# A four-block attention kernel: the gates' sigmoid by a tangent on ScalarE instead of VectorE's reciprocal, a copy made a subtraction, and new orders

**Profile.** How to read it: one execution, slowest core, us unless ns; L and a number is a source line. 1 busy time by engine, 2 the same in 40 slices (tenths; PEclk the granted TensorE clock), 3 DMA queues, 4 the chain that set the end, 5 groups by cost and what they waited for, 6 DMA issues and landing times. The chain is left out here.

```text
span 4138.4 us, 119122 instructions
## 1 busy us (share of the span) xinstructions
PE 3703.7 (89%) x45824; PEld 2658.9 (64%) x45824; DVE 3290.0 (79%) x7238; ACT 2310.4 (56%) x5089; POOL 1311.2 (32%) x1898
## 2 busy tenths in 40 slices
PE   4788999999999999999999999999999999999986
PEld 3456666666676666666666667666667666666654
DVE  3588888888888888888888888888888888888763
ACT  0345565555565555566555556555556555556653
POOL 2432333332333332333332233333233333233210
PEclk9999999999999999999999999999999999999997
DMA  2223233333223333323333223333322333332321
GB/s 68 64 65 77 59 80 85 84 86 78 70 67 84 85 85 78 73 63 85 85 86 84 70 64 80 85 84 86 78 70 67 84 85 85 78 73 64 85 73 43
DMA packets 226039, 315.09 MB, mean 76 GB/s; under 512 B 141814, under 2 KB 150888, under 8 KB 225372
## 3 DMA queue, kind: packets, MB, share of 16 engines
q1 hardware_dynamic: 225628, 308.59, 30.6%
HBM read 159.63 MB, written 6.55 MB: 40 GB/s over the span
## 5 line engine op out<-in xcount | busy, mean ns | idle before, releaser
L1841 ACT ACTIVATE prob<-unit 128x400 f32<-128x400 f32 x3072 | 1424.3, 502 | 886.2 <-PE unit L1529 780.6
L2033 DVE TENSOR_REDUCE mx<-rowmax 128x1 f32<-128x481 f32 (+3 forms) x2496 | 1548.6, 648 | 251.7 <-PE rowmax L1498 243.7
L1529 PE MATMUL unit<-q_stack,k_stack 128*128 128x200 bf16 x6144 | 919.4, 259 | 128.2 <-PEq L2360 123.8
L1498 PE MATMUL rowmax<-khi,q_rows 128*128 128x481 bf16 (+3 forms) x2496 | 878.7, 386 | 77.2 <-DVE mx L2033 74.0
L1529 PEld LDWEIGHTS unit<-q_stack,k_stack 128*128 128x128 bf16 x6144 | 541.4, 101 | 459.3 <-issue 240.7
L1540 PE MATMUL pv_acc<-prob,v_aug 128*9 128x100 f32 x24576 | 721.5, 254 | 13.0 <-ACT prob L1841 12.4
L1540 PEld LDWEIGHTS pv_acc<-prob,v_aug 128*9 128x9 f32 x24576 | 490.1, 91 | 265.9 <-issue 158.8
L1498 PEld LDWEIGHTS rowmax<-khi,q_rows 128*128 128x128 bf16 (+1 forms) x2496 | 248.4, 105 | 272.3 <-DVE mx L2033 133.3
L2281 POOL TENSOR_TENSOR kf<-kf,khi 128x481 f32<-128x481 f32 (+1 forms) x192 | 213.3, 1111 | 470.9 <-ACT kf L1809 466.3
L2269 POOL TENSOR_TENSOR stat_cross<-stat_cross,minus_half 100x1 f32<-100x1 f32 x96 | 53.1, 553 | 641.3 <-DVE stat_cross L1969 641.3
L2285 POOL TENSOR_TENSOR klo<-kf,kmid 128x481 bf16<-128x481 f32 (+1 forms) x192 | 212.1, 1105 | 15.4
(11 more groups left out here) (190 smaller groups left out, 6234.5 us busy)
## 6 DMA issues: line engine op xcount, KB each, us to landing
ctxT<-in_ctxT SPq DMA_DIRECT2D x160, 722.0 KB, 5.4
k_stack<-khi SPq DMA_DIRECT2D x1536, 45.1 KB, 2.1
k_stack<-kmid SPq DMA_DIRECT2D x1024, 45.1 KB, 2.1
k_stack<-klo SPq DMA_DIRECT2D x512, 45.1 KB, 2.1
ctxN<-in_ctx_main SPq DMA_DIRECT2D x32, 704.0 KB
q_stack<-q_parts SPq DMA_DIRECT2D x768, 12.5 KB
q_stack<-mrow SPq DMA_DIRECT2D x128, 0.8 KB
x<-in_x SPq DMA_DIRECT2D x32, 50.0 KB
```

The lines of the kernel that those rows point to most:

```text
L1498: mm(rowmax[0:w, n % 2, 0:cw], flat[:, t * P:t * P + w], kpart[L, "hi"][:, at:at + cw], start=True, stop=True).then_inc(sem(f"max{L}_score ...
L1529: last = mm(unit[:, u % 2, i * 2 * T:(i + 1) * 2 * T], k_stack[:, p, at:at + P], qs[:, 2 * p * T:2 * (p + 1) * T], start=True, stop=True)
L1841: nc.scalar.activation(prob[u % PROBS][:], unit[:, u % 2, 0:GROUP * T], ACT.Exp, scale=scale).then_inc(sem(f"prob{L}"), 1)
L2033: v.tensor_reduce(mx[L][0:w, t, s:s + 1], rowmax[0:w, n % 2, 0:K_CUTS[s][1]], AX.X, ALU.max).then_inc(sem(f"max{L}_read"), 1)
```

**Starting point.**

| what | before |
| --- | --- |
| median time | 4142.92 us |
| profiled execution: time, span | 4142.89 us, 4138.4 us |
| PE / DVE / ACT / POOL busy, share of span | 89% / 79% / 56% / 32% |
| mean granted TensorE clock | 0.937 |
| exponential of the block 0 gate, ACT, 32 of them | 446 ns, first at 95.4 us, last at 3809.8 us |
| exponential of the block 2 gate, ACT, 32 of them | 528 ns |
| table loads on ACT in the whole run | 1, of 1283 ns |
| cast that makes the middle query part, DVE, 64 of them | shortest 211 ns, median 1656, longest 2756 |
| GpSimd's product for the first attention's query rows, 32 of them | 2938 ns |
| last multiplication of the gates, DVE | 575 ns (128x400), 470 ns (114x300) |

**Computes.**

```python
# block 0, x is (32, 100, 128)
h = rms_norm(x, ff_norm_w) @ ff_w1 + ff_b1
a, g = jnp.split(h, 2, axis=-1)
x = x + jax.nn.silu(g) * a @ ff_w2 + ff_b2            # silu(g) = g * sigmoid(g)
...
# block 2
h = x @ Wff1 + bff1
lin, gelu = jnp.split(h, 2, axis=-1)
h = lin * (gelu * jax.nn.sigmoid(1.702 * gelu))
return h @ Wff2 + bff2
...
# every attention: softmax(q k^T * scale) v; block 3 is attention over the context alone, no heads
```

**Change tried.** In both gates ACT computes a tanh where it computed an exponential, and DVE does two fused instructions where it did a multiplication, an addition, a reciprocal and a multiplication. The middle part of the query split is written by a second subtraction instead of by a cast of the first one's result. The table `PLACES` has new numbers in nearly every row of every kind of iteration; on DVE in the loop 137 of 154 steps stand at another position, by up to 18 positions, on PE 270 of 297, by up to 44.

```diff
-  nc.scalar.activation(egate[0:FF0, 0:FF0_TILES, :], gate[0:FF0, 0:FF0_TILES, :], ACT.Exp, scale=-1.0).then_inc(sem("eg0"), 1)
+  nc.scalar.activation(egate[0:FF0, 0:FF0_TILES, :], gate[0:FF0, 0:FF0_TILES, :], ACT.Tanh, scale=0.5).then_inc(sem("eg0"), 1)
...
-  nc.scalar.activation(egate[:], gate[:], ACT.Exp, scale=-GELU).then_inc(sem("eg2"), 1)
+  nc.scalar.activation(egate[:], gate[:], ACT.Tanh, scale=0.5 * GELU).then_inc(sem("eg2"), 1)
...
   link(v.tensor_tensor(qr[:], qf[:], qpart["hi"][:], ALU.subtract))
-  v.tensor_copy(qpart["mid"][:], qr[:]).then_inc(sem(f"q{L}_mid"), 1)
+  v.tensor_tensor(qpart["mid"][:], qf[:], qpart["hi"][:], ALU.subtract).then_inc(sem(f"q{L}_mid"), 1)
   dve.wait_ge(*nth(f"q{L}_mid", 1))
   v.tensor_tensor(qpart["lo"][:], qr[:], qpart["mid"][:], ALU.subtract).then_inc(sem(f"q{L}_lo"), 1)
...
-  v.tensor_tensor(hid[0:m, 0:tiles, :], hid[0:m, 0:tiles, :], g, ALU.mult)
+  v.scalar_tensor_tensor(hid[0:m, 0:tiles, :], hid[0:m, 0:tiles, :], 0.5, g, ALU.mult, ALU.mult
+                         ).then_inc(sem("gated" + tag), 1)
   yield tick + 4
   dve.wait_ge(*nth("eg" + tag, 1))
-  link(v.tensor_scalar(e, e, 1.0, None, ALU.add))
-  link(v.reciprocal(e, e))
-  v.tensor_tensor(hid[0:m, 0:tiles, :], hid[0:m, 0:tiles, :], e, ALU.mult).then_inc(sem("hid" + tag), 1)
+  dve.wait_ge(*nth("gated" + tag, 1))
+  v.scalar_tensor_tensor(hid[0:m, 0:tiles, :], e, 1.0, hid[0:m, 0:tiles, :], ALU.add, ALU.mult
+                         ).then_inc(sem("hid" + tag), 1)
...
 PLACES, "loop", "scalar", "local":
   [2, 29, 31, 34.5, 36.5, 38.5, 40.5, 41, 43, 45, 47, 49, 51, 68],
-  [7.709, 43.988, 45.886, 53.757, 56.225, 58.291, 60.358, 62.024, 64.753, 67.656, 69.804, 71.544,
-   73.201, 98.472]),
+  [6.929, 45.61, 47.889, 53.042, 55.314, 57.393, 59.666, 61.366, 64.76, 67.203, 69.352, 71.194,
+   72.973, 92.706]),
...
```

More of the change, by code:

```diff
@@ L132 @@
                  29.391, 31.203, 32.996, 34.79, 36.918, 38.962, 41.911, 43.181, 44.451, 45.721, 47.283, 48.844,
-                 52.63, 53.335, 54.787, 59.637]),
+                 52.63, 53.335, 54.787, 57.243]),
         },
@@ L146 @@
                  24.805, 26.803, 32.279, 34.072, 35.442, 36.2, 37.486, 38.244, 39.529, 41.43, 50.895, 51.259,
-                 52.382, 53.001, 54.244, 55.696, 56.745, 60.581]),
+                 52.382, 53.001, 54.244, 55.696, 56.745, 58.187]),
         },
@@ L165 @@
                 [77.7, 89.1, 100.5, 111.9],
-                [22.716, 29.916, 37.717, 44.916]),
+                [20.67, 27.87, 35.07, 42.27]),
             "maxima1": (
                 [19.85, 32, 44.15, 56.3],
-                [37.117, 52.117, 53.092, 60.917]),
+                [49.47, 50.07, 52.227, 59.469]),
         },
@@ L173 @@
                 [0.1, 1.2, 45, 47, 49, 52, 54, 56],
-                [0, 0.675, 7.457, 9.746, 12.032, 15.237, 17.527, 19.816]),
+                [0, 0.675, 7.457, 9.746, 12.032, 15.237, 17.729, 19.816]),
             "local": (
@@ L192 @@
                 [0.6, 46, 48, 50, 53, 55, 57],
-                [0.371, 8.548, 10.836, 13.121, 16.6, 18.889, 21.178]),
+                [0.371, 8.548, 10.836, 13.121, 16.6, 19.091, 21.178]),
             "local": (
                 [2, 29, 31, 34.5, 36.5, 38.5, 40.5, 41, 43, 45, 47, 49, 51, 68],
-                [6.857, 32.154, 33.966, 38.226, 40.139, 42.205, 44.271, 44.831, 46.101, 47.371, 48.641, 50.244,
-                 51.806, 60.161]),
+                [6.857, 32.54, 34.352, 38.612, 40.524, 42.59, 44.656, 45.216, 46.659, 48.044, 49.314, 50.941,
+                 52.547, 60.663]),
         },
@@ L201 @@
                 [1.8, 58.5],
-                [1.19, 2.434]),
+                [1.19, 2.49]),
             "local": (
@@ L220 @@
                 [6, 47, 49, 51],
-                [1.758, 9.746, 13.202, 19.725]),
+                [1.758, 9.746, 13.202, 17.678]),
             "local": (
                 [3, 5.5, 8, 14, 16, 18, 20, 22, 24, 26, 28, 33.8, 35.8, 37.2, 37.8, 39.2, 39.8, 41.2, 42.5, 60],
[2 rows of a table removed]
[2 rows of a table added]
         },
@@ L234 @@
                 [0.2, 5, 50],
-                [1.2, 4.336, 44.775]),
+                [1.2, 4.817, 63.549]),
             "cross1": (
                 [14, 98],
-                [9.05, 85.901]),
+                [8.922, 83.775]),
             "stacks1": (
                 [77.7, 89.1, 100.5, 111.9],
-                [22.6, 29.8, 37, 51.975]),
+                [33.549, 40.749, 47.949, 55.749]),
             "maxima1": (
                 [19.85, 32, 44.15, 56.3],
-                [59.175, 59.775, 71.443, 84.59]),
+                [55.149, 62.949, 71.553, 79.524]),
         },
@@ L288 @@
                  45.35, 50, 66, 69, 72, 73.8, 75.6, 77.4, 78.2, 79.7, 81.2, 82.7, 87],
[5 rows of a table removed]
[5 rows of a table added]
             "prep1": (
                 [0.6, 46, 48, 50, 53, 55, 57],
[1 row of a table removed]
[1 row of a table added]
             "local": (
                 [2, 29, 31, 34.5, 36.5, 38.5, 40.5, 41, 43, 45, 47, 49, 51, 68],
-                [7.281, 32.146, 34.141, 38.784, 40.681, 42.718, 45.256, 45.816, 47.259, 49.233, 50.503, 52.065,
-                 53.626, 74.763]),
+                [7.152, 30.291, 32.317, 36.577, 40.694, 41.736, 44.616, 46.138, 47.408, 48.678, 49.978, 51.756,
+                 53.811, 81.347]),
             "keys2": (
                 [98.7, 100.7, 102.7],
-                [48.125, 54.536, 58.633]),
+                [62.344, 64.899, 67.311]),
         },
@@ L330 @@
                 [3, 5.5, 8, 14, 16, 18, 20, 22, 24, 26, 28, 33.8, 35.8, 37.2, 37.8, 39.2, 39.8, 41.2, 42.5, 60],
-                [3.299, 9.05, 10.437, 16.794, 18.201, 22.51, 23.918, 25.325, 26.879, 28.877, 30.875, 37.631, 39.529,
-                 40.562, 41.595, 42.628, 43.661, 44.694, 46.769, 58.813]),
[2 rows of a table added]
             "prep1": (
                 [6, 47, 49, 51],
-                [4.336, 10.987, 13.893, 19.609]),
[4 rows of a table added]
             "keys2": (
                 [99.5, 101.5, 103.5],
[L338 to L341, removed]
[1 row of a table added]
         },
@@ L348 @@
                 [0]),
+            "stacks2": (
+                [7, 12.5, 24, 30, 35.5, 47],
+                [1.2, 8.4, 16.8, 24, 27, 41.577]),
+            "cross1": (
+                [14, 98],
+                [15.6, 105.136]),
+            "maxima2": (
+                [22.55, 36.5, 50.45, 64.4],
+                [16.2, 34.2, 39.974, 66.158]),
             "prep1": (
                 [0.2, 5, 50],
[L351 to L360, removed]
+                [24.6, 25.2, 48.777]),
             "stacks1": (
                 [77.7, 89.1, 100.5, 111.9],
-                [60.47, 73.83, 85.323, 94.964]),
+                [58.958, 69.117, 81.835, 92.768]),
             "maxima1": (
                 [19.85, 32, 44.15, 56.3],
-                [67.67, 81.03, 92.523, 102.164]),
+                [76.317, 80.714, 91.581, 103.232]),
         },
@@ L490 @@
                  39.65, 41, 42.35, 43.7, 44.375, 45.05, 46.4, 47.75, 49.1, 50.45, 51.8, 56.525],
[8 rows of a table removed]
[4 rows of a table added]
         },
         "gpsimd": {
+            "local": (
[3 rows of a table added]
             "prep1": (
                 [6, 47, 49, 51],
-                [3.044, 11.462, 14.368, 28.965]),
-            "local": (
[3 rows of a table removed]
[1 row of a table added]
             "cross1": (
                 [58, 61, 91],
[1 row of a table removed]
[1 row of a table added]
             "keys2": (
                 [99.5, 101.5, 103.5],
[1 row of a table removed]
[1 row of a table added]
         },
@@ L522 @@
                 [0.3, 37],
-                [1.2, 61.584]),
+                [1.2, 72.815]),
+            "prep1": (
+                [0.2, 5, 50],
+                [3, 10.8, 53.461]),
             "stacks2": (
                 [7, 12.5, 24, 30, 35.5, 47],
-                [3, 10.8, 18.6, 32.536, 33.136, 47.184]),
+                [3.6, 12.6, 20.4, 33.571, 34.171, 46.261]),
+            "maxima2": (
+                [22.55, 36.5, 50.45, 64.4],
+                [19.8, 27.6, 42.297, 77.755]),
             "cross1": (
                 [14, 98],
-                [10.2, 113.915]),
-            "prep1": (
-                [0.2, 5, 50],
-                [18, 26.4, 54.384]),
-            "maxima2": (
-                [22.55, 36.5, 50.45, 64.4],
-                [25.8, 40.336, 45.516, 72.487]),
+                [28.2, 112.353]),
             "stacks1": (
                 [77.7, 89.1, 100.5, 111.9],
-                [65.287, 79.333, 91.743, 104.52]),
+                [65.615, 78.955, 88.821, 100.945]),
             "maxima1": (
                 [19.85, 32, 44.15, 56.3],
-                [75.284, 86.533, 98.942, 111.72]),
+                [74.885, 86.155, 99.529, 108.145]),
         },
@@ L558 @@
                  45.45, 47, 48.55, 50.1, 50.41, 51.65, 53.2, 54.75, 56.3, 57.85, 59.4, 60.95, 62.5, 64.05, 64.36],
[7 rows of a table removed]
```

(78 more changed lines are left out.)

**After the run.** Run time went up by 1.1%.

The change makes the kernel slower: 4190.02 us (median of 4 runs, 4186.15 to 4191.65) against 4142.51 us before, a ratio of 1.0108 (95% interval 1.0094 to 1.0122). I had forecast 4086 us and a range of 4030 to 4132.

The account below looks back on a forecast made before the run. The prediction held that no one engine bounds the loop by itself, with PE at 92% of an iteration. It summed 45 us from the loop and about 12 us from fill and drain to 57 us, giving 4086 us, range 4030 to 4132.

Parts of the forecast that it names:

- The rival: Whole kernel: the new orders fit the chip worse than the old, by a few us per iteration; no chance of its own.
- a fifth of DVE's saving: Loop: about a fifth of the time taken off DVE shortens the iteration, 1.6 us in each of 28, or 45 us.
- DVE's saving: DVE, gates and query split: it loses about 7.7 us of work per batch, 247 us in all.
- the 5.3 us of reciprocal and addition: DVE, both gates: reciprocals and additions go, 5.3 us per batch, as fused instructions replace two multiplications of the same size.
- The 2.4 us per batch of the query split: DVE, middle query part: a subtraction isn't held up beside GpSimd's product as the cast is; two save 2.4 us per batch.
- "About 12 us" from fill and drain: Fill and drain iterations: the chain through the gates is bare there, so the change gives about 12 us more.
- The table load: ACT, gates: tanh needs another function table, four loads of 1.28 us per batch, 164 us; about 4170 us, chance 1 in 20.

**Why the prediction was wrong.**

**The main cause.** The new orders put work behind the score work, at the end of each loop iteration. There the last two value pieces of the first attention (the matmuls that make its values, with ACT's copies of them) run last, one after the other through one PSUM bank, at half TensorE clock: 2.0 us each, with a wait of 0.78 us between them, where before they took 1.1 us at full clock. The mean iteration went from 122.85 to 125.06 us: 1.2 us shorter up to the self-attention's 32 small products, where the score work has run out, and 3.4 us longer behind their start. With the last key piece of the second attention alone moved back among the score units the kernel took 4201.7 us, and with the middle value piece moved back too it took 4141.1 us. So moving that one piece gave 60.6 us, more than the whole loss of 47.5. The kernel before with the two value pieces and the key piece put last took 4349.8 us.

**As the traces read, most of this cost came by way of the clock.** In the kernel before, the granted clock of TensorE falls to half 8.5 us behind the start of the small products. In one of three iterations of the full change it falls at the same point, and that iteration takes 122.3 us, less than before: its end part is 1.7 us longer, the rest 2.2 us shorter. In the other two the clock falls 2.0 and 3.2 us behind that start, and they take 125.7 and 127.4 us; the whole net loss is in them. With the key piece alone moved back, an iteration takes 126.3 us where the clock falls 2.4 us behind the start, but 123.2 where it falls 4.2 us behind it, and that is what an iteration takes with the value piece moved back too (123.5 us in the mean). That the late piece brings the loss is shown by moving it; that it does so mostly through a clock that is at half for longer is read from iterations of two traces, and no run kept the clock up with the pieces left last.

**The step that failed: the new orders had no term in the sum.** The prediction named them only as a rival, "by a few us per iteration", and gave faster a chance of 0.84. The rival is what came, 2.2 us per iteration. The diff shows its ground without a run: in the loop the last two places of the first attention's value pieces on PE went from 101.2 and 107.9 to 112.0 and 113.9, the largest there. With the new arithmetic in both, the new orders cost 63.4 us (4190.0 against 4126.7), and with the old arithmetic in both 281 us (4424.8 against 4143.7).

**A second step failed: a fifth of DVE's saving was to arrive in the loop, 1.6 us of each of 28 iterations.** With the new arithmetic alone, in the old orders, the iteration is 122.87 us against 122.85. Nothing arrives, though DVE is busy for 5 us less in it. Up to the start of the small products PE is busy for 105.1 of 107.9 us, and behind it a chain of dependent steps runs, which with DVE busy for 8.4 us in it instead of 10.0 is as long as before (15.1 us). That holds for the old orders: in the new ones PE waits on DVE's row maxima for 227.5 us with the old arithmetic and 95.9 us with the new, and the arithmetic is worth 235 us. So the share that arrives depends on the orders, and one fifth was right for neither.

**A third: DVE's saving was over-sized.** The sum had 7.7 us per batch, 247 us. It was 162 us with the arithmetic alone, the 5.3 us of reciprocal and addition with small losses, and 110 us in the full change. The 2.4 us per batch of the query split failed. The prediction said that a subtraction isn't held up beside GpSimd's product of 2.94 us as the cast is, but there it took 2.80 us where the cast had taken 2.75. I had inferred it from a first subtraction that took 0.26 us beside the same product, but that one had started 0.05 us ahead of it. The Trainium skill (SBUF — State Buffer, Who interferes with whom) states that a DVE instruction with two inputs in SBUF contends with a GpSimd instruction that reads SBUF, and that the order of issue decides which of the two is blocked. The trace agrees, in order of time:

```profile
1629.13 0.26 DVE L2018 TENSOR_TENSOR qr<-qf,qhi 128x100 f32<-128x100 f32 x1
1629.18 2.94 POOL L2335 TENSOR_TENSOR q_rows<-qhi,head_mask 128x1600 bf16<-128x1600 bf16 x1 [1.38 <-DVE qhi L2016]
1629.43 2.80 DVE L2019 TENSOR_TENSOR qmid<-qf,qhi 128x100 bf16<-128x100 f32 x1
```

The new orders put more of DVE's work beside GpSimd's. The fused multiplication of the smaller gate is among it, 1279 ns in the mean instead of 471; the plain multiplication took 1277 ns in the new orders.

**"About 12 us" from fill and drain had the right size.** With the new arithmetic alone, fill is 3.7 us shorter and the stretch from the start of the last loop iteration to the end 9.8 us, 13.5 us in all, with the mean loop iteration as it was. That this is the chain through the gates is argued and wasn't tried by a run.

**The table load, given 1 in 20, didn't come.** The run has one load. The tanh takes 538 and 461 ns where the exponential took 529 and 447 before, and that is the orders' doing: in the old orders the tanh takes 530 and 447 ns, and in the new ones the exponential takes 538 and 461. The Trainium skill (ScalarE: Activation LUTs, Table sets) puts tanh in the set of exp, and the trace agrees.

**What stays open.** With the key piece and the middle value piece moved back the full change is at 4141.1 us, while the new arithmetic in the old orders takes 4126.7. The loop iteration is 123.53 us in the one and 122.87 in the other; which other steps of the new orders cost this 0.7 us wasn't tried. What sets the moment at which the clock falls wasn't tried either.

**What to carry to other kernels.**

Work freed on an engine gives time only where that engine ends last: before pricing a lighter DVE, cut the iteration into stages and look at which engine is full in each; in the old orders none of 5 us arrived in the loop, and nearly all of the gain came from fill and drain. The same saving was worth 235 us in orders in which PE waited on DVE, so price it in the orders it will run in. In this pipelined loop with a barrier, the stretch between the end of the bulk work and the barrier was the dearest place: it is a chain, its mean granted clock was 0.63 against 0.96 ahead of it, and a piece cost there both when it stood last (60.6 us for one) and when it stood in front of a link of the chain (with all three pieces moved back, the last one before such a link, the kernel took 4231.4 us). When a change brings new orders, read first what now stands last in each engine's order, and give the orders a term of their own in the sum.

**What the runs showed of the hardware.**

One trace held three lengths of the same iteration, in turn: 122.3, 125.7 and 127.4 us, with the same instructions. They differ by the granted clock. Windows of 2 us of the first and the second kind, from the start of the self-attention's small products, show it (length; busy time of PE, PEld, DVE, ACT and POOL; granted clock, DMA share, GB/s):

```profile
1606.17:1608.17 2.00, 2.00 (x24) 2.00 (x23) 1.94 (x4) 0.60 (x2) 0.00 (x0) 1.00 0.31 63
1608.17:1610.17 2.00, 2.00 (x23) 2.00 (x22) 0.98 (x6) 0.00 (x0) 0.00 (x0) 1.00 0.35 69
...
1728.75:1730.75 2.00, 2.00 (x24) 2.00 (x23) 1.94 (x4) 0.60 (x2) 0.00 (x0) 0.99 0.26 54
1730.75:1732.75 2.00, 2.00 (x14) 2.00 (x14) 0.35 (x4) 0.00 (x0) 0.00 (x0) 0.50 0.35 71
```

In the first the clock stays at 2.4 GHz until 1614.67 us, 8.2 us before the iteration ends; in the second it falls to 1.2 GHz at 1730.73 us, while PE is busy for the whole of the window. That makes the end part 19.87 us instead of 16.72. In the third kind it falls 3.2 us behind the start of the small products, and once more early in the iteration, where PE stands still for 2 us while DVE is held up beside GpSimd, and is at half for some 7 us after. The other two kinds have the same standstill, and there the granted clock stays at 1.00 (1508.59 to 1510.59 and 1630.89 to 1632.89 us). The first of these windows of the third kind is the standstill:

```profile
1756.62:1758.62 2.00, 0.00 (x0) 0.00 (x0) 1.97 (x3) 0.30 (x1) 1.26 (x1) 0.85 0.94 361
1758.62:1760.62 2.00, 1.70 (x27) 1.03 (x27) 1.89 (x5) 0.75 (x2) 0.00 (x0) 0.50 0.65 129
1760.62:1762.62 2.00, 2.00 (x17) 1.61 (x10) 0.34 (x2) 1.93 (x4) 0.00 (x0) 0.50 0.00 0
```

The mean of the loop, 125.06 us, is 2.8 us above the first kind, so without the earlier falls of the clock the iteration would be 0.5 us shorter than that of before; that is worked out, not run.
